# First row tile of a fused graph-attention kernel: mask moved from TensorE to the common path, quarter loads, loops written out

## The chip, the cores and the metric

The kernel runs on one core of a Trainium2 chip. A core has five engines that run their own instruction queues and meet at semaphores: TensorE (PE in the profile; its weight loads are PEld), VectorE (DVE), ScalarE (ACT), GpSimd (POOL) and SyncE (SP), which here only issues DMA transfers. The metric is the device time of one launch in microseconds (us). The kernel before took a median of 482.97 us in 3 runs (482.79 to 483.24).

## What is computed

Layer norm of x plus a graph attention over x. x has 4096 rows of 128, adj is 4096 x 4096 int32. The helper below is called as `layernorm(x + attention(x, adj, W, b))`.

```python
hw = hidden[None, :, :] * W[:, None, :]
e = jnp.einsum('knd,md->knm', hw, hidden) + b[:, None, None]
e = jax.nn.leaky_relu(e, negative_slope=0.2)
alpha = jnp.where(adj == 1, e[0], -9e15)
alpha = jnp.where(adj == 2, e[1], alpha)
...
alpha = jax.nn.softmax(alpha, axis=-1)
return alpha @ hidden
```

adj as drawn holds only 0 and 1, so one head of the four is used on the fast path. The kernel keeps a general path behind a flag that it computes at the end; it does not run for these inputs.

## The kernel before, in words

**Tiling.** The 4096 rows are 32 row tiles of 128; a pair `j` is two row tiles. Each row tile is worked in four chunks of 1024 columns (`c` = 0 to 3, "quarters"), and each chunk in two units of 512, so a tile has `UNITS` = 8 steps and a pair 16 steps `r`. Every engine runs the same list of steps, and a lag (`MASKED_LAG`, `RELU_LAG`, `EXP_LAG`, `T_LAG`, ...) says how many steps after the score matmuls of a unit its own part comes. The order of work on an engine is thus written out by hand by the order of calls in its `pair` function; there is no planner.

**Set-up.** x comes in four quarters (L299). PE transposes each (`make_xT`, L443) into two slots of PSUM, `set_up_ps`. ACT and DVE split the transposed x, the transposed x times the weight, and x itself into two fp16 parts each: the high part on ACT (`xT_high` L617, `xwT_high` L627, `x_high` L634), the low part on DVE (`split_xT` L777, `split_xwT` L786, `do_x_low` L794). Parts of quarters 2 and 3 are interleaved with the first row tile, at the steps named in the `pair` functions (L738 to L744, L1018 to L1033).

**A row tile on the common path** (tiles 1 to 31 before). PE makes scores of a unit with three fp16 matmuls (L470, L471, L479). POOL turns the int32 adjacency of a chunk into an additive mask (`make_mask`, L362). DVE adds the mask to the scores of a chunk, writes `probs` and keeps the running maximum `chunk_max` (`do_masked`, L877, counted by `masked_ready`). ACT makes the leaky part with a Relu from `probs` (`do_relu`, L679); POOL adds it back for chunks 0 to 2 (`leaky`, L368), DVE for chunk 3 (`do_last_leaky`, L890). DVE forms the shift from the maximum (`do_max`), ACT the exponentials (L705). PE transposes them (L521), ACT and DVE split them into fp16 parts (`do_high` L716, `do_low` L830), PE multiplies them with x (`mix_unit`, L548 and L550), and the tail of a tile normalizes and stores.

**The first row tile before** (`HEAD` = 1). PE adds the mask with a matmul by a bf16 identity (L504), so PSUM holds masked scores; ACT takes the Relu straight from PSUM (`do_head_relu`, L661), DVE adds both and takes the maximum in one pass (`do_head_masked`, L845), and one small operation gives the shift (`do_head_max`, L858). POOL makes only masks for this tile. PE reaches the scores of tile 1 at step 8 of pair 0 and the first transposes of tile 0 at step 11; the scores of chunk 3 of tile 1 stand at step 14 and wait for the second `do_masked` of tile 1, which stands at step 12 of DVE behind `split_xwT(3)` and the first `do_low`.

**Queues.** SP issues all loads on one queue in program order: x quarters 0 and 1, the first half of adjacency tile 0, x quarters 2 and 3, then three more halves (L299 to L304). Later tiles are one transfer each. PE, ACT and DVE write out two pairs and the drain and run the others in a hardware loop (`over_pairs`, L251); POOL and SP have loops of their own.

## Time and profile before

| | before |
|---|---|
| median of 3 runs | 482.97 us (482.79 to 483.24) |
| profiled execution, its time | 482.95 us |
| its span, first to last instruction | 481.1 us |
| PE busy | 464.2 us (96%) |
| DVE busy | 434.5 us (90%) |
| ACT busy | 438.5 us (91%) |
| POOL busy | 394.5 us (82%) |
| instructions | 12945 |

The busy time of PE is that of matmuls, which overlap; their ends are modelled. In the views below a line begins with the start of an instruction in us from the start of the span and its duration; "x8" means eight of the kind in a row; in square brackets stands how long the engine had been idle before it and what ended that. Durations of neighbours on DVE and ACT overlap a little, so the step from start to start is some 0.08 us shorter than the duration.

### The profile page before, as it was taken

To read this page: it belongs to the slowest core of one execution; us is meant where nothing else is said; L and a number is where in the kernel's file an instruction comes from. 1 tells how busy PE (TensorE), PEld (TensorE's weight loads), DVE (VectorE), ACT (ScalarE), POOL (GpSimd) and SP (SyncE) were. 2 spreads that over 40 slices of the span, in tenths; PEclk is the share of its full clock that TensorE was granted. 3 is DMA by queue.
4 is the path that set the end of the run, shared out by engine and by line. 5 is a ranking of instruction groups with operands and counts; after the bars stand their busy time and mean duration, and the time that the engine had idled before them with its cause. 6 is when DMAs were issued, how large, how long until landed. Compare 5 with 4: busy or idle time off the path is not lost.

```text
span 481.1 us, 12945 instructions
## 1 busy us (share of the span) xinstructions
PE 464.2 (96%) x3891; PEld 359.5 (75%) x3891; DVE 434.5 (90%) x859; ACT 438.5 (91%) x558; POOL 394.5 (82%) x327
## 2 busy tenths in 40 slices
PE   6889999999999999999999999999999999999984
PEld 5457777777777777777777777777777777777773
DVE  5989999999999999999999999999999999999984
ACT  5898999999999999999999999999999999999991
POOL 1768888988888898888889888888988888898720
PEclk9999999999999999999999999999999999999998
DMA  7954423344443334444333444333444433340000
GB/s 255 408 211 177 166 81 138 158 180 174 180 150 104 133 158 180 174 180 144 105 132 163 180 174 180 138 113 127 168 179 175 180 136 108 132 169 5 2 7 21
DMA packets 12304, 71.51 MB, mean 149 GB/s; under 512 B 1792, under 2 KB 7936, under 8 KB 7936
## 3 DMA queue, kind: packets, MB, share of 16 engines
q1 hardware_dynamic: 11616, 71.31, 39.5%
q8 instruction: 8, 0.13, 0.1%
q10 hardware_dynamic: 672, 0.00, 0.1%
q14 instruction: 8, 0.07, 0.0%
HBM read 69.21 MB, written 2.10 MB: 148 GB/s over the span
## 4 chain that ended last, share of the span: by engine, by line
PE 86%; DVE 7%; issue 3%; POOL 1%; ACT 1%; DMA 1%; POOLq 0%; DVEq 0%; ACTq 0%
PE work_ps L548 22%; PE work_ps L521 21%; PE work_ps L550 11%; PE score_ps L470 10%; PE score_ps L479 10%; PE score_ps L471 10%; DVE probT_lo L830 2%; DVE probs L877 2%; POOL probs L368 1%; DMA x<-in_x 1%; DVE xwT_lo L786 1%; DVE xT_lo L777 1%; DVE probs L845 1%; DVE xparts L794 0%; ACT xwT_hi L627 0%
## 5 line engine op out<-in xcount | busy, mean ns | idle before, releaser
L368 POOL TENSOR_TENSOR probs<-probs,relu 128x1024 f32<-128x1024 f32 x93 | 220.3, 2368 | 45.6 <-ACT relu L679 44.7
L548 PE MATMUL work_ps<-xparts,probT_hi 128*128 128x257 f16 x1024 | 196.0, 274 | 1.4 <-DVE y L937 0.6
L830 DVE SCALAR_TENSOR_TENSOR probT_lo<-work_ps,probT_hi 128x512 f16<-128x512 f32 x256 | 174.5, 682 | 23.8 <-ACT probT_hi L716 23.2
L550 PE MATMUL work_ps<-xparts,probT_lo 128*128 128x129 f16 x1024 | 184.0, 218 | 0.0
L716 ACT ACTIVATE probT_hi<-work_ps 128x512 f16<-128x512 f32 x256 | 152.4, 596 | 27.7 <-PE work_ps L521 11.1
L521 PEld LDWEIGHTS work_ps<-ident,probs 128*128 128x128 f32 x1024 | 126.7, 140 | 48.6 <-issue 1.6
L362 POOL TENSOR_SCALAR mask<-adj 128x1024 bf16<-128x1024 int32 x128 | 149.3, 1167 | 14.8 <-DMA adj<-in_adj 12.5
L521 PE MATMUL work_ps<-ident,probs 128*128 128x128 f32 x1024 | 153.4, 273 | 1.0 <-DVE probT_lo L830 1.0
L705 ACT ACTIVATE probs<-probs,shift 128x1024 f32<-128x1024 f32 x128 | 146.4, 1144 | 0.1
L679 ACT ACTIVATE relu<-probs,relu_bias 128x1024 f32<-128x1024 f32 x124 | 141.8, 1144 | 0.0
L877 DVE CUSTOM_DVE_ANT_0 probs<-score_ps,mask,chunk_max 128x1024 f32<-128x1024 f32 x93 | 118.6, 1275 | 8.1 <-issue 8.0
L548 PEld LDWEIGHTS work_ps<-xparts,probT_hi 128*128 128x128 f16 x1024 | 99.0, 97 | 14.1 <-DVE y L937 1.4
L550 PEld LDWEIGHTS work_ps<-xparts,probT_lo 128*128 128x128 f16 x1024 | 100.5, 98 | 2.7
L470 PE MATMUL score_ps<-xT_hi,xwT_hi 128*128 128x512 f16 x248 | 93.8, 378 | 3.2 <-DVE chunk_max L845 1.7
L479 PE MATMUL score_ps<-xT_hi,xwT_lo 128*128 128x512 f16 x248 | 94.0, 379 | 0.0
L471 PE MATMUL score_ps<-xT_lo,xwT_hi 128*128 128x512 f16 x248 | 93.9, 379 | 0.0
L890 DVE TENSOR_TENSOR probs<-probs,relu 128x1024 f32<-128x1024 f32 x31 | 53.6, 1727 | 0.0
L479 PEld LDWEIGHTS score_ps<-xT_hi,xwT_lo 128*128 (+1 forms) x248 | 24.2, 97 | 29.4
L877 DVE CUSTOM_DVE_ANT_0 probs<-score_ps,mask 128x1024 f32<-128x1024 f32 x31 | 37.6, 1213 | 0.0
L470 PEld LDWEIGHTS score_ps<-xT_hi,xwT_hi 128*128 (+1 forms) x248 | 23.8, 96 | 8.5 <-DVE chunk_max L845 1.9
L471 PEld LDWEIGHTS score_ps<-xT_lo,xwT_hi 128*128 (+1 forms) x248 | 24.0, 97 | 0.6
L373 POOL TENSOR_SCALAR var_eps<-mean_var 128x1 f32<-128x1 f32 x32 | 7.1, 222 | 18.1 <-DVE mean_var L946 15.5
(67 smaller groups left out, 195.1 us busy)
## 6 DMA issues: line engine op xcount, KB each, us to landing
adj<-in_adj SPq DMA_DIRECT2D x30, 2048.0 KB, 7.3
adj<-in_adj SPq DMA_DIRECT2D x4, 1024.0 KB, 12.9
x<-in_x SPq DMA_DIRECT2D x4, 512.0 KB, 8.5
out<-normed SPq DMA_DIRECT2D x32, 64.0 KB, 1.5
w_col<-in_L_gnn_W ACTq DMA_DIRECT2D x1, 2.0 KB, 4.6
b_all<-in_L_gnn_b ACTq DMA_DIRECT2D x1, 2.0 KB, 6.6
```

The lines of the kernel that those rows point to most:

```text
L362: nc.gpsimd.tensor_scalar(in_blocks(mask[:, s, cols]), in_rows(adj[:, s, cols]), -1.0, BIG, ALU.add, ALU.mult).then_inc(mask_ready, 1)
L368: nc.gpsimd.tensor_tensor(part, part, relu[:, c % 2, :], ALU.add).then_inc(leaky_ready, 1)
L470: nc.tensor.matmul(out, xwT_hi[:, rows], xT_hi[:, cols], start=True, stop=False)
L471: nc.tensor.matmul(out, xwT_hi[:, rows], xT_lo[:, cols], start=False, stop=False)
L479: nc.tensor.matmul(out, xwT_lo[:, rows], xT_hi[:, cols], start=False, stop=True)\
L521: last = nc.tensor.transpose(trans_ps[:, g % 3, P * k:P * k + P], probs[:, off % 2, m:m + P], ident[:, :])
L548: nc.tensor.matmul(mixed_ps[:, 0:2 * D + 1], hi, xparts[:, m, 0:2 * D + 1], start=(m == 0), stop=False, skip_group_check=True)
L550: last = nc.tensor.matmul(mixed_ps[:, D:2 * D + 1], lo, xparts[:, m, D:2 * D + 1], start=False, stop=(m == TILES - 1), skip_group_check=True)
L705: nc.scalar.activation(part, part, ACT.Exp, bias=shift[:, s:s + 1], scale=1.0 / SCORE_SCALE).then_inc(probs_ready, 1)
L716: nc.scalar.activation(probT_hi[:, g % 4, :], trans_ps[:, g % 3, :], ACT.Copy, scale=PROB_SCALE).then_inc(high_ready, 1)
L830: nc.vector.scalar_tensor_tensor(out=probT_lo[:, g % 4, :], in0=trans_ps[:, g % 3, :], scalar=PROB_SCALE, in1=probT_hi[:, g % 4, :], op0=A ...
L877: nc.vector.tensor_tensor_reduce(out=probs[:, s, HALF * c:HALF * c + HALF], in0=score_ps[:, c % 2, :], in1=mask[:, s, HALF * c:HALF * c + ...
```

## The change

Five things. (1) `HEAD` becomes 0: the first row tile takes the common path. The mask matmuls on PE and the three head functions go; `do_masked`, `do_relu`, `leaky`, `do_last_leaky` and `do_max` now run for tile 0 too. (2) The first two adjacency tiles come in quarters, each with its own semaphore, and the first quarter of tile 0 is issued ahead of the second x quarter. (3) PE, ACT and DVE write out all 16 pairs and the drain. (4) The warm-up of PE is eight fp32 matmuls instead of ten transposes, and four more follow the transposes of x quarter 0. (5) Parts of the set-up move to later steps: `x_high(2)`, `xwT_high(1)`, `do_x_low(2)` and `split_xwT(1)` leave the prologue, and `x_high(3)`, `do_x_low(3)` stand elsewhere.

```diff
-        WARM_UP = 10
-        HEAD = 1
+        WARM_UP = 8
+        KEEP_WARM = 4
+        HEAD = 0
...
+        def written_out(pair, drained=2):
+            for j in range(PAIRS + drained):
+                pair(j)
...
+            def begin_adj(s, c):
+                cols = slice(HALF * c, HALF * c + HALF)
+                sp.dma_start(adj[:, s, cols], adj_rows[s, :, 0, cols])\
+                    .then_inc(adj_begun[s][c] if c < QUARTERS - 1 else adj_loaded[s], 16)
             for c in range(QUARTERS):
                 sp.dma_start(x[:, n * c:n * c + n, :], x_rows[:, n // 2 * c:n // 2 * c + n // 2, :, :]).then_inc(x_loaded[c], 16)
-                if c == 1:
-                    sp.dma_start(adj[:, 0, 0:N // 2], adj_rows[0, :, 0, 0:N // 2]).then_inc(adj_begun[0], 16)
-            sp.dma_start(adj[:, 0, N // 2:N], adj_rows[0, :, 0, N // 2:N]).then_inc(adj_loaded[0], 16)
-            sp.dma_start(adj[:, 1, 0:N // 2], adj_rows[1, :, 0, 0:N // 2]).then_inc(adj_begun[1], 16)
-            sp.dma_start(adj[:, 1, N // 2:N], adj_rows[1, :, 0, N // 2:N]).then_inc(adj_loaded[1], 16)
+                if c < 2:
+                    begin_adj(0, c)
+            for c in range(2, QUARTERS):
+                begin_adj(0, c)
+            for c in range(QUARTERS):
+                begin_adj(1, c)
...
-                if first(i, 2) and c < 2:
-                    pool.wait_ge(adj_begun[s], 16)
+                if first(i, 2) and c < QUARTERS - 1:
+                    pool.wait_ge(adj_begun[s][c], 16)
...
             for k in range(WARM_UP):
-                nc.tensor.transpose(score_ps[:, 1, 0:P], ident[:, :], ident[:, :])
+                nc.tensor.matmul(score_ps[:, 1, 0:P], ident[:, :], ident[:, :], start=True, stop=True)
             make_xT(0)
+            for k in range(KEEP_WARM):
+                nc.tensor.matmul(score_ps[:, 1, 0:P], ident[:, :], ident[:, :], start=True, stop=True)
             make_xT(1)
...
                 for out, cols in halves:
-                    nc.tensor.matmul(out, xwT_hi[:, 0:P], xT_lo[:, cols], start=False, stop=False)
-                if c == 0:
-                    pe.wait_ge(ident_mask_ready, 1)
-                pe.wait_ge(mask_ready, c + 1)
-                for out, cols in halves:
-                    nc.tensor.matmul(out, ident_mask[:, :], mask[:, 0, cols], start=False, stop=True)\
+                    nc.tensor.matmul(out, xwT_hi[:, 0:P], xT_lo[:, cols], start=False, stop=True)\
                         .then_inc(scores_ready, 1)
...
-            over_pairs(pe, pair, peeled=2)
+            written_out(pair)
...
             xT_high(1)
-            x_high(2)
-            xwT_high(1)
-            def do_head_relu(j, r):
...
+                if first(i) and c == 0:
+                    act.wait_ge(bias_ready, 3)
                 act.wait_ge(masked_ready, q + 1)
...
+                    if isinstance(j, int) and j == 0 and r == 2:
+                        xwT_high(1)
                     if isinstance(j, int) and j == 0 and r in (3, 5):
                         xT_high(2 + r // 4)
-                    if isinstance(j, int) and j == 0 and r == 7:
-                        x_high(3)
-            over_pairs(act, pair, peeled=2)
+                    if isinstance(j, int) and j == 0 and r in (5, 7):
+                        x_high(r // 2)
+            written_out(pair)
...
             split_xT(1)
-            do_x_low(2)
-            split_xwT(1)
...
-                    do_head_masked(j, r)
...
+                    if isinstance(j, int) and j == 0 and r == 3:
+                        split_xwT(1)
                     if isinstance(j, int) and j == 0 and r in (4, 6):
                         split_xT(r // 2)
-                    if isinstance(j, int) and j == 0 and r == 8:
-                        do_x_low(3)
+                    if isinstance(j, int) and j == 0 and r in (8, 10):
+                        do_x_low(r // 2 - 2)
...
-                    do_head_max(j, r)
...
-            over_pairs(dve, pair, peeled=2)
+            written_out(pair)
```

## Rows read from the trace of the kernel before

**Rows 1.** Windows: us; busy us (instructions) of PE, PEld, DVE, ACT, POOL; PEclk; DMA

```profile
24.00:36.00 12.00, 10.19 (x75) 6.98 (x76) 10.56 (x17) 11.01 (x14) 7.86 (x7) 1.00 0.55 212
...
200.00:250.00 50.00, 50.00 (x428) 39.02 (x426) 46.29 (x98) 47.55 (x62) 45.07 (x38) 1.00 0.38 143
```

**Rows 2.** Timeline of PE in the loop: start, duration, engine, line, operation, idle

```profile
112.25 0.38 PE L470 MATMUL score_ps<-xT_hi,xwT_hi 128*128 128x512 f16 x1
...
114.00 0.38 PE L470 MATMUL score_ps<-xT_hi,xwT_hi 128*128 128x512 f16 x1
```

**Rows 3.** Timeline of PE in the first 40 us

```profile
1.56 2.40 PE L449 MATMUL score_ps<-ident 128*128 128x128 f32 x10 [1.56 <-POOL ident L347]
5.18 1.97 PE L443 MATMUL work_ps<-ident,x 128*128 128x128 f32 x8 [1.22 <-DMA x<-in_x]
8.39 1.97 PE L443 MATMUL work_ps<-ident,x 128*128 128x128 f32 x8 [1.25 <-DMA x<-in_x]
...
13.57 1.20 PE L443 MATMUL work_ps<-ident,x 128*128 128x128 f32 x8
...
20.56 0.60 PE L499 MATMUL score_ps<-xT_lo,xwT_hi 128*128 128x512 f16 x2
...
24.73 0.39 PE L470 MATMUL score_ps<-xT_hi,xwT_hi 128*128 128x512 f16 x1 [1.39 <-DVE chunk_max L845]
...
30.24 0.39 PE L470 MATMUL score_ps<-xT_hi,xwT_hi 128*128 128x512 f16 x1 [0.65 <-DVE chunk_max L877]
...
34.43 0.38 PE L470 MATMUL score_ps<-xT_hi,xwT_hi 128*128 128x512 f16 x1
...
36.19 0.38 PE L470 MATMUL score_ps<-xT_hi,xwT_hi 128*128 128x512 f16 x1
```

**Rows 4.** Waits of PE from 30 to 100 us: total, times, longest

```profile
PE score_ps L470 <- DVE chunk_max L877: 1.1, 2, 0.7
```

**Rows 5.** Timeline of DVE in the first 30 us

```profile
6.67 1.22 DVE L794 SCALAR_TENSOR_TENSOR xparts<-x,xparts 128x1024 f16<-128x1024 f32 x1
8.50 1.22 DVE L777 SCALAR_TENSOR_TENSOR xT_lo<-work_ps,xT_hi 128x1024 f16<-128x1024 f32 x1 [0.62 <-ACT xwT_hi L640]
...
10.02 1.22 DVE L794 SCALAR_TENSOR_TENSOR xparts<-x,xparts 128x1024 f16<-128x1024 f32 x1
...
21.66 1.81 DVE L794 SCALAR_TENSOR_TENSOR xparts<-x,xparts 128x1024 f16<-128x1024 f32 x1
...
28.90 1.27 DVE L877 CUSTOM_DVE_ANT_0 probs<-score_ps,mask,chunk_max 128x1024 f32<-128x1024 f32 x1
```

**Rows 6.** One line of the kernel, L877 on DVE: idle time before it, times

```profile
  issue: 8.0, 28
```

**Rows 7.** Timeline of POOL in the first 30 us

```profile
11.02 2.28 POOL L362 TENSOR_SCALAR mask<-adj 128x1024 bf16<-128x1024 int32 x2 [8.99 <-DMA adj<-in_adj]
16.37 2.23 POOL L362 TENSOR_SCALAR mask<-adj 128x1024 bf16<-128x1024 int32 x2 [3.08 <-DMA adj<-in_adj]
...
21.23 3.21 POOL L362 TENSOR_SCALAR mask<-adj 128x1024 bf16<-128x1024 int32 x2 [0.18 <-DMA adj<-in_adj]
...
28.69 2.36 POOL L368 TENSOR_TENSOR probs<-probs,relu 128x1024 f32<-128x1024 f32 x1 [3.65 <-ACT relu L679]
```

**Rows 8.** Timeline of ACT in the first 25 us

```profile
8.37 1.06 ACT L634 ACTIVATE xparts<-x 128x1024 f16<-128x1024 f32 x1
...
22.65 2.11 ACT L627 ACTIVATE xwT_hi<-work_ps,w_scaled 128x1024 f16<-128x1024 f32 x2
```

**Rows 9.** Timeline of DVE, two leaky passes of chunk 3

```profile
40.47 1.21 DVE L890 TENSOR_TENSOR probs<-probs,relu 128x1024 f32<-128x1024 f32 x1
...
67.83 1.76 DVE L890 TENSOR_TENSOR probs<-probs,relu 128x1024 f32<-128x1024 f32 x1
```

**Rows 10.** Windows at the end, columns as in rows 1

```profile
474.00:476.00 2.00, 0.15 (x2) 0.00 (x0) 1.35 (x5) 0.00 (x0) 0.00 (x1) 1.00 0.15 41
...
478.00:479.00 1.00, 0.00 (x0) 0.00 (x0) 0.00 (x0) 0.00 (x0) 0.00 (x0) 0.55 0.34 90
```

More of the change, by code:

```diff
@@ L149, in graph_attention @@
         xwT_split = sem("xwT_split")
-        adj_begun = [sem(f"adj_begun{s}") for s in range(2)]
+        adj_begun = [[sem(f"adj_begun{s}{c}") for c in range(QUARTERS - 1)] for s in range(2)]
         bias_ready = sem("bias_ready")
@@ L644, in _ @@
             xT_high(1)
-            x_high(2)
-            xwT_high(1)
-            def do_head_relu(j, r):
-                off, u = back(r, HEAD_RELU_LAG)
-                i = 2 * j + off
-                if u % 2 or not first(i, HEAD) or not exists(i):
-                    return
-                c = u // 2
-                q = QUARTERS * i + c
-                if q == 0:
-                    act.wait_ge(bias_ready, 3)
-                act.wait_ge(scores_ready, 2 * q + 2)
-                if q >= 2:
-                    act.wait_ge(masked_ready, q - 1)
-                nc.scalar.activation(relu[:, c % 2, :], score_ps[:, c % 2, :], ACT.Relu,
-                                     bias=relu_bias[:, :], scale=KINK).then_inc(relu_ready, 1)
             def do_relu(j, r):
@@ L732, in pair @@
                 for r in range(2 * UNITS):
-                    do_head_relu(j, r)
                     do_high(j, r)
@@ L832, in do_low @@
                     .then_inc(low_ready, 1)
-            def do_head_masked(j, r):
-                off, u = back(r, HEAD_MASKED_LAG)
-                i = 2 * j + off
-                if u % 2 or not first(i, HEAD) or not exists(i):
-                    return
-                c, s = u // 2, off % 2
-                q = QUARTERS * i + c
-                dve.wait_ge(relu_ready, q + 1)
-                if c:
-                    dve.wait_ge(masked_ready, q)
-                nc.vector.tensor_tensor_reduce(
-                    out=probs[:, s, HALF * c:HALF * c + HALF], in0=score_ps[:, c % 2, :], in1=relu[:, c % 2, :],
-                    scale=1.0, scalar=chunk_max[:, s, c - 1:c] if c else -3e38, op0=ALU.add, op1=ALU.max,
-                    accum_out=chunk_max[:, s, c:c + 1]).then_inc(masked_ready, 1)
-            def do_head_max(j, r):
-                off, u = back(r, HEAD_MASKED_LAG + 6)
-                i = 2 * j + off
-                if u or not first(i, HEAD) or not exists(i):
-                    return
-                s = off % 2
-                dve.wait_ge(masked_ready, QUARTERS * i + QUARTERS)
-                nc.vector.tensor_scalar(shift[:, s:s + 1], chunk_max[:, s, QUARTERS - 1:QUARTERS], -1.0 / SCORE_SCALE,
-                                        None, ALU.mult).then_inc(shift_ready, 1)
             def do_masked(j, r):
```

## The prediction

> **What bounds the kernel now.** I read the windows first, then each engine's timeline of the first 40 us, then what ended PE's idle time. In a late window PE is busy all 50 of 50 us while DVE, ACT and POOL each rest for some 2.5 us or more [rows 1], and one step with a score group, four transposes and four pairs of mix matmuls takes 1.75 us from start to start [rows 2]. So TensorE sets the pace there. The head is different: between 24 and 36 us PE is busy 10.2 of 12 us [rows 1]. Its last long wait there ends at 30.24 us: the score group of step r=14 (tile 1, last chunk) waits 0.65 us for `chunk_max`, the second masked pass of tile 1 on DVE [rows 3]. Over the 70 us from 30 on, PE waits 1.1 us in two pieces, that 0.65 among them [rows 4], and then not until the tail. So I treat the end as this one start (30.24) plus a constant, and the question is where the change puts it. DVE reaches that pass with no gap: it runs on from 8.50 to past 30 us (in the views its idle shows only before 8.50) and starts the pass at 28.90 [rows 5]. **In the head DVE is the bound**, PE waits for it.
>
> The profiled execution took 482.95 us (span 481.1, so 1.85 around it), 0.02 below the median 482.97 of the three runs; sums below are made on 482.95.
>
> **What costs nothing.** *Mask matmuls:* eight leave PE. Their width is that of L499, whose two take 0.6 us, 0.43 up to the next start [rows 3]; with two at the slower clock that is about 2.2 us of PE time. It all lies where PE waits for DVE, so 0; without that cover it would be a gain of 2.2. *Written out:* PE's step is 1.76 us in the already written-out pairs (34.43 to 36.19) and 1.75 in the loop (112.25 to 114.00) [rows 2, 3]: 0 per tile. DVE does lose time in the loop, 8.0 us over 28 passes, 0.29 us per tile, ended by "issue" [rows 6]; PE is full there, so it is spare time, worth 0 to 0.3 once in the tail. I take 0.1. *Warm-up:* no row shows an fp32 matmul that is not a transpose. One costs at least a transpose's 0.24 us (2.40 for ten), and at twice that eight end at 5.4 us, 0.2 after x quarter 0 is there (5.18) [rows 3]. The eight transposes of an x quarter took 1.97 us cold, and 1.20 where only the first was cold [rows 3], so about 1.0 warm. PE now works from 1.56 almost without rest, so I expect the faster level from somewhere in 5 to 9 us, and count on it: x transposes done at 6.2, not 7.15 (5.18 plus 1.97). DVE cannot use more than 0.70 of that, as its own first split of xparts runs to 7.80 (6.67 plus 1.13) [rows 5]; the bounds are -0.70 and +0.2, I take -0.70. The four keep-warm matmuls run before x quarter 1 is there: 0, at worst 0.7 where it is early.
>
> **The DVE ledger up to the pass that starts at 28.90.**
>
> 1. *Start:* first split at 7.80 instead of 8.50: -0.70.
> 2. *x quarter 1 lands later.* An adjacency quarter (0.5 MB) stands ahead of it. x quarter 1 landed at 8.39 [rows 3], and the next 1 MB at 11.02 [rows 7], so 0.5 MB is 1.3 us: x quarter 1 at 9.7 (8.4 if the small early packets were the brake, 10.4 if they slow it once more). Behind that wait on ACT stand `x_high(1)` (1.06 us [rows 8]), then `xwT_high(0)` and `xT_high(1)`; on DVE, free at 9.32, `x_low(1)` (10.02 before [rows 5]) starts at 10.78. Idle +1.46.
> The steps of DVE then follow at 1.06 to 1.20 us (durations of 1.14 to 1.28 that overlap by 0.08): `split_xwT(0)` 11.91, `split_xT(1)` 12.97, pass 0 14.10, `split_xwT(1)` 15.33, pass 1 16.53, `split_xT(2)` 17.73, pass 2 19.60, `split_xT(3)` 20.80, pass 3 22.66, with the waits of the next item in them.
>
> 3. *Masked passes 2 and 3 of tile 0.* The order puts each right behind the split of xT that its own scores still need: split, two PE matmuls (0.6 us [rows 3]), pass. Before, the head relu and another DVE step lay between. Idle 0.7 twice: +1.39, and 0.1 at `split_xwT(1)`.
> 4. *Relu now waits for the masked pass*, where before it read PSUM ahead of it. Queued behind the relu of chunk 3 on ACT are `xwT_high(2)` and `(3)`, then the exps; DVE's `split_xwT(2)` waits for the first. The masked pass of chunk 3 is done at 23.94 (22.66 plus 1.28), then relu 1.04 and `xwT_high(2)` 1.11 (2.11 for two [rows 8]): 26.17, where DVE, after `x_low(2)` and the max operations, is free at 25.5. Idle +0.67. Before, both were at 22.65, under the DVE work.
> 5. *New DVE work:* the last leaky pass of tile 0, 1.21 us unhindered [rows 9], 1.13 from start to start; two max operations and a sum where one shift was, about +0.25. `x_low(2)`, `x_low(3)` and `split_xwT(1)` only move. `x_low(3)` took 1.81 before, next to POOL masks, against 1.22 for `x_low(1)` [rows 5, 7]; counted bare here it gives -0.60.
>
> Sum: -0.70 + 1.46 + 1.49 + 0.67 + 1.13 + 0.25 - 0.60 = **+3.7 us**. The pass starts at 32.6, PE's r=14 group at 33.9.
>
> 6. *DVE and POOL on the same memory.* An `x_low` pass and the leaky pass both read two tensors from SBUF. At 21.66 such a pass took 1.81 instead of 1.22 us and the two POOL masks beside it 3.21 instead of 2.28 [rows 5, 7]; the leaky pass takes 1.76 at 67.83, beside a mask, against 1.21 at 40.47 [rows 9]. So each waits for the other's instruction to end. In the new head POOL has no rest: the fourth mask of tile 0 follows its quarter, which lands with the same bytes ahead of it, so at 16.37 as before [rows 7]; then leaky(0,0), mask(1,0), leaky(0,1), mask(1,1), leaky(0,2), mask(1,2), mask(1,3) at 2.36 [rows 7] and 1.15: 17.5, 19.9, 21.0, 23.4, 24.5, 26.9, 28, 29.3 without hindrance. `x_low(2)` (23.9) meets mask(1,1) and waits 0.7, nearly all inside item 4's idle; `x_low(3)` (28.5) meets mask(1,2) and waits 0.7; the leaky pass waits 0.1 behind the small max copy or 1.2 behind mask(1,3). Bounds 0 and 2.0; I take **+0.9**.
>
> The Trainium skill's page "SBUF — State Buffer", section "SBUF: two separate sides", has the pair of ports shared by DVE and GpSimd held for a whole instruction by whoever starts first. By that rule a pass that meets a leaky add waits for the rest of it, and the sum is nearer the upper bound of item 6. The trace agrees: in both rows with a wait the loss is about what was left of the other's instruction.
>
> If x quarter 1 lands at 8.4 after all, little is won: relu of chunk 3 also waits for leaky(0,1) (its relu buffer), done at 23.4 on POOL, so item 4 starts at 23.5 instead of 24.0. POOL's chain alone (23.4, then 1.04, 1.11, and on DVE 1.20, 1.14, 1.13, 1.13, 1.20, 0.60, 1.28) gives 33.2, which is +3.0; it falls to +2.5 only if the fourth adjacency quarter is 0.5 earlier.
>
> **Forecast:** 482.95 + 3.7 + 0.9 - 0.1 = 487.4 us (span 485.6), slower by 0.9%. Its own range is 485.0 (POOL's chain at +2.5, tail -0.3, rounded) to 488.8 (item 6 at 2.0, x at 10.4).
>
> **Rivals.**
>
> *TensorE falls back to its slower level in the head.* By the same adding up PE rests from 25.5 to 28.2, and again from 30.5 to 32 or more, with some 2.5 us of work in nine. In the trace of before a rest of 1.39 us (to 24.73) left it at the faster level [rows 3]; at the end PE stops soon after 474 and the granted clock reads 0.55 from 478 to 479 [rows 10], which is the lower level, 1.2 GHz. For it: little work for long. Against it: no single rest as long as that final one. Price: at half speed from 33.9 on, for about as long as PE worked cold from 8.39 until its transposes were quick at 13.57 ([rows 3], 5 us, half of it lost, less what other waits hide): +2.0, so 489.4. The Trainium skill's page "TensorE: Matmul & The Clock Gate", section "Why this matters for your kernels", warns of rests between bursts of matmuls, since the clock falls with them. By that rule this rival would be what happens if the rests are long enough. Chance 0.14.
>
> *Faster: the loop's cost was on the path.* DVE's 0.29 us per tile, or PE's own branch, would go from 28 tiles. If PE's pace followed it whole, 8.0 us go and the time is 482.95 + 4.5 - 8.0 = 479.4. It decides from 0.16 us per tile, where 28 tiles outweigh 4.5. For it: the 8.0 us [rows 6]. Against it: the step of PE is as long in the written-out pairs as in the loop. Chance 0.05.
>
> *The head is no later: about 483.* The floor of DVE's work with no idle at all is 7.80 + 21.15 = 28.95, against 28.90 before; so even a perfect new order gives nothing back, and the time would be 483.0. For it: the engines may overlap more than I have them. Against it: POOL's chain. Chance 0.05. That also says why faster needs the loop: the head holds more DVE work than before.
>
> **How the numbers follow.** Forecast 0.70, slower clock 0.14, loop 0.05, no later 0.05; 0.06 is left for what I do not see (straight code starving an engine of instructions, say; the four written-out tiles of before show no such rest), mostly on the slow side. What a measurement here can tell from no change is 0.2%, about 1 us. Faster 0.06, same 0.06, slower 0.88. The range takes the forecast's own and the clock's: 485.0 to 490.0; outside are the loop, no later, and most of the rest.
>
> **What would show it.** Item 2: x quarter 1's transposes on PE near 9.7. Item 3: DVE idle near 0.7 ahead of two masked passes, ended by PE. Item 4: `xwT_high(2)` at about 25 instead of 22.65, the first exp at about 27. Item 6: `x_low` or leaky passes longer than 1.5 us in the head. The sum: PE's r=14 group starts at 34 to 35 and PE is full from there, with 1.75 us per step. Wrong if that group starts before 32, if DVE rests less than 2 us in the head, or if PE's step in the tiles after 70 us is not 1.75.

## The result, and the profile after

| | before | after |
|---|---|---|
| median of 4 runs each | 482.96 us (482.79 to 483.24) | 491.42 us (491.26 to 492.04) |
| ratio | | 1.0177 (95%: 1.0159 to 1.0195) |
| profiled execution: time, span | 482.95, 481.1 us | 491.26, 489.4 us |
| PE's group of step r=14 starts | 30.24 us | 36.07 us |
| from there to PE's next group | 2.44 us | 4.09 us |
| last normalized row, start (DVE) | 476.91 us | 484.31 us |
| from there to the end of the span | 4.19 us | 5.09 us |
| mean granted clock of TensorE | 0.997 | 0.987 |

The kernel is slower by 8.5 us, 3.9 us more than forecast in the profiled run (491.26 against 487.4). The middle of the table says where the span's 8.3 us lie: 5.83 in the head, 1.65 right behind it, and 0.90 behind the last row; the stretch between gives 0.08 back. The last normalized row, before and after:

```profile
476.91 0.35 DVE L952 TENSOR_SCALAR normed<-y,mean_var,rstd 128x128 f32<-128x128 f32 x1 [1.11 <-POOL rstd L376]
```

```profile
484.31 0.35 DVE L917 TENSOR_SCALAR normed<-y,mean_var,rstd 128x128 f32<-128x128 f32 x1 [1.10 <-POOL rstd L388]
```

Windows of the kernel after (columns as in [rows 1], to which the first two answer):

```profile
24.00:36.00 12.00, 7.11 (x29) 3.42 (x27) 11.34 (x16) 9.10 (x11) 10.65 (x8) 0.86 0.46 172
200.00:250.00 50.00, 50.00 (x431) 39.19 (x429) 47.41 (x90) 47.24 (x61) 43.76 (x36) 1.00 0.44 167
...
30.00:31.00 1.00, 1.00 (x4) 0.42 (x3) 1.00 (x1) 0.97 (x3) 0.81 (x1) 0.50 0.06 16
...
35.00:36.00 1.00, 0.00 (x0) 0.00 (x0) 1.00 (x3) 0.58 (x1) 1.00 (x2) 1.00 0.95 410
...
37.00:38.00 1.00, 1.00 (x7) 0.88 (x6) 1.00 (x2) 0.22 (x2) 0.72 (x1) 0.50 0.09 33
...
40.00:41.00 1.00, 1.00 (x9) 0.68 (x8) 0.00 (x0) 0.00 (x0) 0.70 (x1) 1.00 0.00 0
```

In the late window nothing has changed: PE is full. Between 24 and 36 us it works 7.11 us instead of 10.19. Look at PEclk, the figure third from the end: twice, shortly after PE has taken up work again, the granted clock goes to 0.50, the lower level of 1.2 GHz (30 to 33 and 37 to 40 us). Before, no window of the head reads below 1.00. That reading does not show the slow start of PE before, though: the transposes at 8.39 took 1.97 us and those at 13.57 took 1.20 [rows 3], with 1.00 in the windows of both. So the falls are told below by the durations of matmuls too.

Timeline of PE after, against [rows 3], and two groups of the tiles behind, against [rows 2]:

```profile
1.56 3.79 PE L461 MATMUL score_ps<-ident 128*128 128x128 f32 x16 [1.56 <-POOL ident L359]
5.14 1.39 PE L455 MATMUL work_ps<-ident,x 128*128 128x128 f32 x8
...
10.46 1.09 PE L455 MATMUL work_ps<-ident,x 128*128 128x128 f32 x8 [3.04 <-DMA x<-in_x]
...
29.52 0.88 PE L530 MATMUL work_ps<-ident,probs 128*128 128x128 f32 x4 [2.84 <-ACT probs L698]
30.20 0.63 PE L484 MATMUL score_ps<-xT_hi,xwT_hi 128*128 128x512 f16 x1
...
36.07 0.39 PE L484 MATMUL score_ps<-xT_hi,xwT_hi 128*128 128x512 f16 x1 [1.13 <-DVE chunk_max L842]
...
37.73 0.42 PE L557 MATMUL work_ps<-xparts,probT_hi 128*128 128x257 f16 x1
...
40.16 0.38 PE L484 MATMUL score_ps<-xT_hi,xwT_hi 128*128 128x512 f16 x1
...
41.25 0.27 PE L557 MATMUL work_ps<-xparts,probT_hi 128*128 128x257 f16 x1
...
112.71 0.38 PE L484 MATMUL score_ps<-xT_hi,xwT_hi 128*128 128x512 f16 x1
...
114.47 0.38 PE L484 MATMUL score_ps<-xT_hi,xwT_hi 128*128 128x512 f16 x1
```

x quarter 1 is there at 10.46 (8.39 before), r=14 starts at 36.07, the step of later tiles is 1.76 (1.75 before). The 4.09 us from 36.07 to 40.16 hold the same work as the 2.44 us from 30.24 to 32.68 before, where the next group is this line:

```profile
32.68 0.38 PE L470 MATMUL score_ps<-xT_hi,xwT_hi 128*128 128x512 f16 x1
```

A score matmul takes 0.63 us at 30.20 and 0.38 at 40.16, a mix matmul 0.42 at 37.73 and 0.27 at 41.25.

Timeline of DVE after, against [rows 5] and, for the leaky pass, [rows 9]:

```profile
7.88 1.23 DVE L771 SCALAR_TENSOR_TENSOR xT_lo<-work_ps,xT_hi 128x1024 f16<-128x1024 f32 x1
...
11.53 1.22 DVE L788 SCALAR_TENSOR_TENSOR xparts<-x,xparts 128x1024 f16<-128x1024 f32 x1 [2.04 <-ACT xparts L643]
...
14.87 1.21 DVE L842 CUSTOM_DVE_ANT_0 probs<-score_ps,mask 128x1024 f32<-128x1024 f32 x1
...
20.59 1.28 DVE L842 CUSTOM_DVE_ANT_0 probs<-score_ps,mask,chunk_max 128x1024 f32<-128x1024 f32 x1 [0.84 <-PE score_ps L513]
...
23.86 1.28 DVE L842 CUSTOM_DVE_ANT_0 probs<-score_ps,mask,chunk_max 128x1024 f32<-128x1024 f32 x1 [0.84 <-PE score_ps L513]
...
27.36 1.28 DVE L780 SCALAR_TENSOR_TENSOR xwT_lo<-work_ps,w_scaled,xwT_hi 128x1024 f16<-128x1024 f32 x1 [0.55 <-ACT xwT_hi L636]
...
29.70 2.18 DVE L788 SCALAR_TENSOR_TENSOR xparts<-x,xparts 128x1024 f16<-128x1024 f32 x1
31.81 1.21 DVE L855 TENSOR_TENSOR probs<-probs,relu 128x1024 f32<-128x1024 f32 x1
...
34.74 1.27 DVE L842 CUSTOM_DVE_ANT_0 probs<-score_ps,mask,chunk_max 128x1024 f32<-128x1024 f32 x1
```

The brackets are the rests of DVE, which sets the pace here: 2.04, 0.84, 0.84, 0.55, together 4.27 us, where before it ran from 8.50 on to that pass without one. The last line is the pass for which r=14 waits, 5.84 later than [rows 5]. Timelines of POOL (against [rows 7]) and of ACT (against [rows 8]):

```profile
25.19 3.32 POOL L380 TENSOR_TENSOR probs<-probs,relu 128x1024 f32<-128x1024 f32 x1
...
29.69 1.11 POOL L374 TENSOR_SCALAR mask<-adj 128x1024 bf16<-128x1024 int32 x1
```

```profile
25.18 1.15 ACT L672 ACTIVATE relu<-probs,relu_bias 128x1024 f32<-128x1024 f32 x1 [1.17 <-DVE chunk_max L842]
26.24 2.10 ACT L636 ACTIVATE xwT_hi<-work_ps,w_scaled 128x1024 f16<-128x1024 f32 x2
```

POOL's leaky add takes 3.32 instead of some 2.35 where DVE's split of x had started 0.13 earlier (25.06), and DVE's split at 29.70 takes 2.18 instead of 1.22 where POOL's mask had started 0.01 earlier (29.69). Two lines of the profile's page (the costliest groups) answer to [rows 6] and [rows 9]:

```profile
L842 DVE CUSTOM_DVE_ANT_0 probs<-score_ps,mask,chunk_max 128x1024 f32<-128x1024 f32 x96 | 122.5, 1276 | 3.8 <-PE score_ps L513 1.7
...
L855 DVE TENSOR_TENSOR probs<-probs,relu 128x1024 f32<-128x1024 f32 x32 | 60.1, 1878 | 0.0
```

The 8.0 us of "issue" are gone, and the time did not follow: spare time of an engine that is not the bound there.

### The profile page after: what moved, and what is told of

Same layout as the page of the kernel before. It is cut to its first block, busy times and chain, and to the rows that moved or that the text cites. A ratio compares the mean times of both kernels' runs of the same rounds, so it can differ in the third digit from the quotient of the medians.

```text
span 489.4 us, 11555 instructions
## 1 busy us (share of the span) xinstructions
PE 464.9 (95%) x3897; PEld 361.2 (74%) x3897; DVE 443.9 (91%) x862; ACT 439.5 (90%) x558; POOL 401.2 (82%) x330
## 4 chain that ended last, share of the span: by engine, by line
PE 86%; DVE 7%; issue 3%; DMA 2%; ACT 1%; SPq 0%; DVEq 0%; POOLq 0%; POOL 0%
PE work_ps L557 22%; PE work_ps L530 21%; PE work_ps L559 11%; PE score_ps L484 10%; PE score_ps L493 10%; PE score_ps L485 10%; DVE probs L842 2%; DMA x<-in_x 2%; DVE probT_lo L822 2%; DVE xparts L788 1%; DVE probs L855 1%; DVE xwT_lo L780 0%; DVE xT_lo L771 0%; ACT probT_hi L709 0%; PE score_ps L513 0%
## 5 line engine op out<-in xcount | busy, mean ns | idle before, releaser
L380 POOL TENSOR_TENSOR probs<-probs,relu 128x1024 f32<-128x1024 f32 x96 | 228.6, 2382 | 48.1 <-ACT relu L672 47.3
L374 POOL TENSOR_SCALAR mask<-adj 128x1024 bf16<-128x1024 int32 x128 | 146.4, 1143 | 13.5 <-DMA adj<-in_adj 11.0
L672 ACT ACTIVATE relu<-probs,relu_bias 128x1024 f32<-128x1024 f32 x128 | 146.0, 1141 | 2.4 <-DVE chunk_max L842 2.3
L842 DVE CUSTOM_DVE_ANT_0 probs<-score_ps,mask,chunk_max 128x1024 f32<-128x1024 f32 x96 | 122.5, 1276 | 3.8 <-PE score_ps L513 1.7
L855 DVE TENSOR_TENSOR probs<-probs,relu 128x1024 f32<-128x1024 f32 x32 | 60.1, 1878 | 0.0
L493 PEld LDWEIGHTS score_ps<-xT_hi,xwT_lo 128*128 128x128 f16 x248 | 24.3, 98 | 29.7 <-issue 0.6
L842 DVE CUSTOM_DVE_ANT_0 probs<-score_ps,mask 128x1024 f32<-128x1024 f32 x32 | 38.9, 1214 | 0.0
L484 PEld LDWEIGHTS score_ps<-xT_hi,xwT_hi 128*128 128x128 f16 x248 | 24.0, 97 | 6.4 <-DVE chunk_max L842 2.3
L485 PEld LDWEIGHTS score_ps<-xT_lo,xwT_hi 128*128 128x128 f16 x248 | 24.2, 97 | 0.8
```

Of the source, the lines that this page charges most:

```text
L374: nc.gpsimd.tensor_scalar(in_blocks(mask[:, s, cols]), in_rows(adj[:, s, cols]), -1.0, BIG, ALU.add, ALU.mult).then_inc(mask_ready, 1)
L380: nc.gpsimd.tensor_tensor(part, part, relu[:, c % 2, :], ALU.add).then_inc(leaky_ready, 1)
L484: nc.tensor.matmul(out, xwT_hi[:, rows], xT_hi[:, cols], start=True, stop=False)
L485: nc.tensor.matmul(out, xwT_hi[:, rows], xT_lo[:, cols], start=False, stop=False)
L493: nc.tensor.matmul(out, xwT_lo[:, rows], xT_hi[:, cols], start=False, stop=True)\
L842: nc.vector.tensor_tensor_reduce(out=probs[:, s, HALF * c:HALF * c + HALF], in0=score_ps[:, c % 2, :], in1=mask[:, s, HALF * c:HALF * c + ...
```

## The experiments

Each ran beside the kernel before (483 us) on one chip. "r=14" is the start of that group on PE in the profiled run (30.24 before, 36.07 after), "end stretch" the time from the start of the last normalized row to the end of the span (4.19 and 5.09).

### One part at a time, on the kernel before

**Straight code.**

```diff
-            over_pairs(pe, pair, peeled=2)
+            written_out(pair)
...
```

(the same on ACT and DVE). 

> The kernel before with one part of the change alone: TensorE, ScalarE and VectorE write out all pairs. Theory: nothing per tile (step 1.75 to 1.76 us), at most some of the 0.9 us that the stretch behind the last store grew by in the kernel after: 482.9 to 483.9. Rival A: the loop cost something on the path (VectorE's 8.0 us of 'issue'): below 482.4. Rival B: straight code takes more than 1 us (instruction fetches): above 484.

Measured: 482.83 us, ratio 0.9998 (0.9989 to 1.0007), r=14 at 30.23, end stretch 4.19. Straight code by itself costs nothing and gives nothing; the 8.0 us were not on the path.

**Warm-up.**

```diff
-        WARM_UP = 10
+        WARM_UP = 8
+        KEEP_WARM = 4
...
-                nc.tensor.transpose(score_ps[:, 1, 0:P], ident[:, :], ident[:, :])
+                nc.tensor.matmul(score_ps[:, 1, 0:P], ident[:, :], ident[:, :], start=True, stop=True)
             make_xT(0)
+            for k in range(KEEP_WARM):
+                nc.tensor.matmul(score_ps[:, 1, 0:P], ident[:, :], ident[:, :], start=True, stop=True)
```

> The kernel before with one part of the change alone: fp32 matmuls as warm-up and four keep-warm matmuls. Theory: x transposes of quarter 0 end 0.3 to 0.7 us earlier and VectorE's first split of the transposed x starts at 8.1 to 8.5 instead of 8.50; as VectorE is the bound of the head, up to 0.4 us come off: 482.5 to 483.0. Rival A (the forecast's item 1): the whole 0.70 comes through: 482.2 to 482.3. Rival B: the keep-warm matmuls stand in the way of x quarter 1: above 483.3.

Measured: 483.20 us, 1.0003 (0.9994 to 1.0012), r=14 at 30.55. DVE's first split of the transposed x started at 8.40, 0.10 earlier, and then waited 0.43 us at 13.76 for ScalarE's split of x quarter 2, which started at 12.67 (12.32 before) behind a wait for the load. Neither the theory's gain nor rival A's came: an earlier start of VectorE was worth nothing here, where a later input of it comes by DMA.

**Quarter loads.**

```diff
-                if c == 1:
-                    sp.dma_start(adj[:, 0, 0:N // 2], adj_rows[0, :, 0, 0:N // 2]).then_inc(adj_begun[0], 16)
+                if c < 2:
+                    begin_adj(0, c)
...
```

> The kernel before with one part of the change alone: the first two adjacency tiles in quarters, the first quarter ahead of the second x quarter. Theory: x quarter 1 comes some 2 us later (10.4 instead of 8.39), VectorE's second split of x starts near 11.5 instead of 10.02, and as VectorE then runs without a rest this reaches the end: 484.2 to 484.8. Rival: the earlier first mask starts the masked passes of tile 0 earlier and gives it back: within 0.3 of before.

Measured: 483.44 us, 1.0011 (1.0002 to 1.0020), r=14 at 30.66. x quarter 1 came at 9.95, and DVE's second split at 11.02 instead of 10.02; but POOL's masks ended earlier, so `do_x_low(3)` took 1.22 instead of 1.81 and gave 0.59 back. The time lies between the ranges of theory and rival, and each mechanism shows: about 1.0 lost, 0.6 won.

**Set-up order.**

```diff
-            x_high(2)
-            xwT_high(1)
...
+                    if isinstance(j, int) and j == 0 and r == 2:
+                        xwT_high(1)
```

(with the other moves of the change). 

> The kernel before with one part of the change alone: the set-up order (x_high(2), xwT_high(1), do_x_low(2), split_xwT(1) out of the prologue, x_high(3) and do_x_low(3) later). Theory: on VectorE, the bound of the head, do_x_low(2) moves but still lies ahead of the second masked pass of tile 1, as does do_x_low(3); the same work is in the way and the time stays: 482.5 to 484. Rival: the order costs by itself, one to two us, and explains what the other parts leave of the 8.5 us (5.7 + 0.5 + 0.3 - 0.1 = 6.4 so far): 484 to 485.5.

Measured: 485.05 us, 1.0040 (1.0027 to 1.0053), r=14 at 32.36: the rival. Timeline of DVE:

```profile
14.44 1.23 DVE L843 CUSTOM_DVE_ANT_0 probs<-score_ps,relu 128x1024 f32<-128x1024 f32 x1 [1.01 <-ACT relu L659]
...
21.12 1.28 DVE L843 CUSTOM_DVE_ANT_0 probs<-score_ps,relu,chunk_max 128x1024 f32<-128x1024 f32 x1 [0.72 <-ACT relu L659]
22.33 2.12 DVE L794 SCALAR_TENSOR_TENSOR xparts<-x,xparts 128x1024 f16<-128x1024 f32 x1
```

The moves take the splits out of the gaps in which they had lain; DVE now rests 1.01 and 0.72 us, and both splits of x still stand ahead of the pass that PE waits for.

**The common path for tile 0.**

```diff
-        HEAD = 1
+        HEAD = 0
...
```

> The kernel before with one part of the change alone: the first row tile on the common path (HEAD = 0), nothing else. Theory: this part carries most of the loss, 3 to 5 us, by GpSimd's leaky adds of tile 0 in the middle of its masks, ScalarE's relu behind the last masked pass and VectorE's extra leaky pass, and with it the fall of the granted clock between 28 and 40 us: 486 to 488.5. Rival: without the late x quarter VectorE and GpSimd fit the extra work in: below 484.5.

Measured: 488.65 us, 1.0118 (1.0102 to 1.0133), r=14 at 35.93. This is the part that costs most: 5.7 us alone, of the 8.5 of all five. The theory was wrong on the clock, in the profiled run at least. PE in this kernel:

```profile
19.36 1.03 PE L492 MATMUL score_ps<-xT_hi,xwT_hi 128*128 128x512 f16 x2 [2.15 <-ACT xT_hi L612]
...
31.23 0.63 PE L516 MATMUL work_ps<-ident,probs 128*128 128x128 f32 x4 [2.84 <-ACT probs L702]
...
35.93 0.39 PE L470 MATMUL score_ps<-xT_hi,xwT_hi 128*128 128x512 f16 x1 [1.12 <-DVE chunk_max L874]
```

At 19.36 two matmuls take 1.03 us (granted clock 0.50 from 20 to 22), and DVE's third masked pass waits 1.73 us for PE there, so some of the 5.7 may be the clock's, at another place than expected; not all of it need come through, as the next pass (25.57) waits 0.85 us for POOL's mask. The rest of 2.84 us before 31.23 is as long as in the kernel after, and the clock stayed at 1.00.

### Two parts together, and the change without one

**Common path and set-up order** on the kernel before. 

> The kernel before with two parts of the change: the first row tile on the common path and the set-up order; loads, loops and warm-up as before. Theory: the order lets tile 0 start its masked passes some 1.5 us earlier than in the common path alone (pass 0 at 15.92 us there), so 1 to 2 us of its 5.7 come back: 486.6 to 487.6, and the rest of the kernel after comes from x quarter 1 that lands late (1 to 1.5) and from the clock (1.65). Rival: the order brings nothing or costs: 488.5 or more.

Measured: 487.85 us, 1.0102 (1.0089 to 1.0117), r=14 at 35.12. The order, a loss of 2.1 us on its own, gives 0.8 back here, since it is made for this path: pass 0 starts at 13.39 instead of 15.92. The theory had 1 to 2 us and at most 487.6. PE in this kernel:

```profile
28.82 1.09 PE L516 MATMUL work_ps<-ident,probs 128*128 128x128 f32 x4 [3.48 <-ACT probs L700]
...
35.12 0.39 PE L470 MATMUL score_ps<-xT_hi,xwT_hi 128*128 128x512 f16 x1 [0.67 <-DVE chunk_max L872]
...
37.56 0.38 PE L470 MATMUL score_ps<-xT_hi,xwT_hi 128*128 128x512 f16 x1
```

The clock is at 0.50 from 28 to 34 us here too, and costs nothing that shows: DVE runs without a rest from 26.67 to its pass at 33.78, PE waits for DVE at 35.12 all the same, and at the faster level again it is at its next group 2.44 us later. From here to the kernel after it is 3.57 us: r=14 is 0.95 later, where the split of x quarter 1 starts at 11.53 instead of 10.07, the stretch behind r=14 is 1.65 longer and the end stretch 0.89.

**The mask on TensorE again**, all other parts as after.

```diff
-        HEAD = 0
+        HEAD = 1
...
```

> The kernel after, with the mask of the first row tile on TensorE again (HEAD = 1 and its three functions); quarter loads, straight code, warm-up and set-up order as after. Theory: most of the loss comes from tile 0 on the common path, so the group of r=14 starts near 31 us, the granted clock does not fall between 28 and 40 us, and 5 to 7 us come back (484.5 to 486.5). Rival: the late x quarter or the set-up order carries the loss; then less than 3 us come back.

Measured: 485.55 us, 1.0051 (1.0038 to 1.0064), 5.9 us less than after; r=14 at 33.17, and no window from 28 to 40 us below 1.00 (10 to 14 us read 0.50 to 0.74). Time and clock are as the theory had them; r=14 is not: the theory had it near 31 us, and the set-up order and the late x quarter are still in the way.

**TensorE kept busy.**

```diff
+                if isinstance(i, int) and i == 1 and u in (2, 5):
+                    for k in range(12 if u == 2 else 10):
+                        nc.tensor.matmul(out, xwT_hi[:, 0:P], xT_hi[:, 0:BANK], start=True, stop=True)
                 nc.tensor.matmul(out, xwT_hi[:, rows], xT_hi[:, cols], start=True, stop=False)
```

> The kernel after, with 12 and 10 extra fp16 matmuls of 512 columns on TensorE, ahead of the units 2 and 5 of tile 1, into the PSUM bank that the unit writes next, so that TensorE works where it rests in the kernel after (26.7 to 29.5 and 33.6 to 36.1 us). Work is added, none is left out. Theory: the granted clock does not fall at 29 to 33 and at 37 to 40 us, and the distance from the start of the group of r=14 to the next group is 2.4 us again instead of 4.09: 1.2 to 1.7 us come back (about 489.9). Rival: the fall of the clock is hidden under what VectorE and GpSimd do anyway, or the extra matmuls cost as much as they save: within 0.3 of after.

Measured: 489.72 us (489.53 to 489.74), 1.70 less than after. PE in this kernel:

```profile
25.08 2.76 PE L486 MATMUL score_ps<-xT_hi,xwT_hi 128*128 128x512 f16 x12 [0.23 <-DVE chunk_max L845]
...
36.02 0.39 PE L487 MATMUL score_ps<-xT_hi,xwT_hi 128*128 128x512 f16 x1 [1.13 <-DVE chunk_max L845]
...
38.46 0.38 PE L487 MATMUL score_ps<-xT_hi,xwT_hi 128*128 128x512 f16 x1
```

r=14 is where it was (36.02), the next group 2.44 us later, and every window from 24 to 44 us reads 1.00. Work on PE that yields nothing makes the kernel faster: the 1.65 us right behind r=14 were the clock. From 11 to 15 us it is low in this run (0.50 to 0.75), and r=14 came no later for it.

**Loops back**, on the kernel after and on the one with the extra matmuls.

```diff
-            written_out(pair)
+            over_pairs(pe, pair, peeled=2)
...
```

> The kernel after, with the hardware loop of TensorE, ScalarE and VectorE back (two pairs written out, the rest looped); all else as after. Theory: the head sets the loss (score group of r=14 at 36.07 us against 30.24) and the long straight code costs only at the end, where the idle time of SyncE's queue ended by TensorE's queue at the last line of the block went from 2.0 to 2.9 us. Then the loops give back some 0.9 us (about 490.5), the group of r=14 stays near 36, and the step of TensorE stays at 1.75 to 1.76. Rival A: straight code also costs something spread over the tiles or in the head: 2 us or more come back. Rival B: the 0.9 us at the end has another cause: within 0.3 of after.

Measured: 489.98 us (489.48 to 490.56), 1.44 less; r=14 at 35.41, end stretch 4.16. In this profile the clock is low from 30 to 41 us and the next group comes 4.69 us later. The gain lies between the theory's 0.9 and rival A's 2, with the clock mixed in; the next pair has no fall of it behind r=14.

> The kernel after with the extra matmuls that keep TensorE busy in tile 1 (work added, none left out) and with the hardware loops back. Theory: straight code together with the common path lengthens the stretch from the start of the last normed row on VectorE to the end of the span from 4.2 to 5.1 or 5.3 us; with loops it is 4.2 again, and the time is 488.6 to 489.0 against 489.72 with straight code. Rival: the stretch has nothing to do with the loops; then the time stays at 489.5 to 489.9.

Measured: 487.92 us, 1.80 less than with straight code, more than either theory said: end stretch 4.06 instead of 5.28 (1.22), r=14 at 35.37 instead of 36.02 (0.65). The next group comes 2.44 us behind r=14, so against the looped kernel without extra matmuls (2.06 us more) the fall of the clock cost 2.25 there. The second piece of the 1.80 begins at the second x quarter. PE in the two looped kernels, first the one without extra matmuls:

```profile
9.69 1.09 PE L455 MATMUL work_ps<-ident,x 128*128 128x128 f32 x8 [2.02 <-DMA x<-in_x]
```

```profile
9.64 1.09 PE L455 MATMUL work_ps<-ident,x 128*128 128x128 f32 x8 [2.15 <-DMA x<-in_x]
```

In three kernels with straight code and the order of loads of the change it landed at 10.34 to 10.46, in three with loops at 9.64 to 9.95. So straight code, free in the kernel before, costs some 1.4 to 1.8 us in the kernel after. The x quarter is late only where the adjacency quarter stands ahead of it: with straight code it landed at 8.38 on the kernel before and at 8.29 with x first. With that quarter ahead, the DMA moved 62 to 75 GB/s from 6.5 to 7 us in the three straight kernels and 167 to 210 in the three with loops. Why, no run settles: the profile has 33 instead of 8 packets on one instruction queue, but none between 4 and 11 us, and the long end stretch (5.09 to 5.28) is found in the four kernels with straight code and the common path, not in those with one of the two (4.06 to 4.58).

**The second x quarter first**, on the kernel after and on the one with the extra matmuls.

```diff
-                if c < 2:
-                    begin_adj(0, c)
+                if c == 1:
+                    begin_adj(0, 0)
+                    begin_adj(0, 1)
```

> The kernel after, with the first adjacency quarter issued behind the second x quarter instead of ahead of it (the quarters stay). Theory: x quarter 1 is there at about 8.4 us instead of 10.44 and VectorE's second split of x starts near 10 instead of 11.53, but the first adjacency quarter comes later and the chain of GpSimd's masks and leaky adds keeps part of the loss: 0.5 to 1.5 us come back (490 to 491). Rival A: VectorE alone sets the head; then 1.5 to 2 us come back (about 489.6). Rival B: GpSimd's chain sets it alone: no change or up to 1 us worse.

Measured: 489.36 us, but single runs lie between 487.5 and 494.5, so no theory is told from this median. The profile is of the run at 487.53: x quarter 1 at 8.29, r=14 at 33.90, 2.2 earlier.

> The kernel after with the extra matmuls that keep TensorE busy in tile 1 (work added, none left out) and with the second x quarter ahead of the first adjacency quarter. Theory: with the clock held the late x quarter shows by itself: VectorE's second split of x starts near 9.7 instead of 11.4 and the group of r=14 at 34 to 35 instead of 36.02, so 1 to 2 us come off 489.72: 487.7 to 488.7, with all runs within 0.5 us. Rival: GpSimd's first mask, later now, holds the masked passes back and less than 0.6 comes off.

Measured: 489.51 us (one run at 487.66, three at 489.5 to 489.6): most runs win 0.2, the rival by its number, though not by its reason. Timelines of DVE and of POOL:

```profile
9.92 2.11 DVE L792 SCALAR_TENSOR_TENSOR xparts<-x,xparts 128x1024 f16<-128x1024 f32 x1
...
24.41 3.40 DVE L792 SCALAR_TENSOR_TENSOR xparts<-x,xparts 128x1024 f16<-128x1024 f32 x1
```

```profile
9.85 3.13 POOL L375 TENSOR_SCALAR mask<-adj 128x1024 bf16<-128x1024 int32 x2 [7.83 <-DMA adj<-in_adj]
...
24.39 2.35 POOL L381 TENSOR_TENSOR probs<-probs,relu 128x1024 f32<-128x1024 f32 x1
```

The split is ready at 9.92, but POOL's mask has begun 0.07 earlier, and at 24.41 POOL's leaky add has begun 0.02 earlier: 2.11 and 3.40 us instead of 1.22. The gain of 1.5 us goes into two collisions (0.89 + 2.18), and r=14 is at 35.98. In the profile at 487.53 the split had started at 9.65, 0.04 ahead of POOL's mask, and took 1.22, and there the gain shows; that would also fit the one run at 487.66, of which there is no profile.

### Three versions meant to beat both

**Splits of x moved on**, to where the mixing needs them (with the set-up order of the change).

```diff
-                    if isinstance(j, int) and j == 0 and r == 8:
-                        do_x_low(3)
+                    if isinstance(j, int) and j == 0 and r in (13, 15):
+                        do_x_low(r // 2 - 4)
...
```

> The kernel before with the set-up order of the change, and do_x_low(2) and do_x_low(3) moved on to steps 13 and 15 of pair 0, behind the second and third masked pass of tile 1 (the mixing of tile 0 needs them only at steps 18 and 20). Theory: if VectorE's work ahead of the second masked pass of tile 1 is the bound of the head, taking 1.14 + 1.73 us out of it brings the group of r=14 forward by 1 to 2.5 us, until POOL's masks or TensorE itself are the bound: 480.5 to 482. Rival: something else holds the head (mask arrival, ScalarE's relus) and the time stays within 0.5 of before.

Measured: 484.61 us, 1.0033 (1.0021 to 1.0045), r=14 at 30.45. The group comes 1.9 us earlier than with the order alone and still 0.2 later than before; the time is above what either side expected.

**The same with quarter loads and warm-up.**

> As the kernel above (set-up order, do_x_low(2) and do_x_low(3) at steps 13 and 15), and with quarter loads in the order x 0, x 1, adjacency quarter 0, x 2, adjacency quarter 1, x 3, then the other quarters, and with the fp32 warm-up; the mask of tile 0 on TensorE and the loops as in the kernel before. Theory: x quarters 1 and 2 land no later than before, the masks start earlier and TensorE is at its faster level by 9 us, so the group of r=14 comes 2 to 3.5 us earlier than 30.24: 479.5 to 481. Rival: TensorE then rests long enough that its clock falls, or the tail of the work on VectorE (do_x_low ahead of the low parts) gives it back: 482 or more.

Measured: 483.80 us (eleven runs at 483.3 to 484.1, one at 488.47), 1.0025 (1.0009 to 1.0042), r=14 at 29.59, 0.65 earlier than before. But the last row starts at 478.01, 1.10 later. Timelines of DVE and of PE:

```profile
30.05 1.77 DVE L804 SCALAR_TENSOR_TENSOR xparts<-x,xparts 128x1024 f16<-128x1024 f32 x1
...
34.15 2.10 DVE L804 SCALAR_TENSOR_TENSOR xparts<-x,xparts 128x1024 f16<-128x1024 f32 x1
```

```profile
36.99 0.27 PE L558 MATMUL work_ps<-xparts,probT_hi 128*128 128x257 f16 x1 [0.20 <-DVE probT_lo L838]
...
38.10 0.39 PE L480 MATMUL score_ps<-xT_hi,xwT_hi 128*128 128x512 f16 x1 [0.28 <-DVE chunk_max L885]
```

Behind r=14 the splits take 1.77 and 2.10 us beside POOL's masks, and PE, which before does not rest between 31 and 60 us, waits for a low part of the mixing (0.20) and for masked passes (0.28, and 0.55 at 48.66): from r=14 to the last row it takes 448.4 us instead of 446.7 in this version, 448.5 in the one before. With DVE at 90% in the tiles, work that was taken out of its head was not hidden behind it here.

**Quarters with x first** on the kernel before. 

> The kernel before with the first two adjacency tiles in quarters, but with the second x quarter ahead of the first adjacency quarter. Theory: x quarter 1 lands at 8.4 as before, GpSimd's masks run earlier and end before VectorE's do_x_low(3), which then takes 1.22 us instead of 1.81, so 0.3 to 0.6 us come off: 482.3 to 482.6. Rival: the eight smaller transfers push x quarter 2 or the last adjacency quarter back and nothing is won: 482.8 or more.

Measured: 483.39 us, 1.0010 (1.0001 to 1.0020), r=14 at 30.71. x quarter 1 came at 8.60, but now DVE waits 0.61 us for ScalarE's split of x quarter 2 (13.80), and `do_x_low(3)` still meets a mask (1.95). The rival held: x quarter 2 came later (12.71 at ScalarE, 12.32 before). No version tried beats the kernel before.

## Why the prediction missed

The sign was right, the size was not: 491.3 in the profiled run against 487.4. By the steps of the prediction:

- **What bounds the kernel now.** Right for the head: DVE's second masked pass of tile 1 sets r=14 in every run. The assumption that the end is this start plus a constant is a step that failed, and twice: by the clock (1.65) and by the end stretch (0.90).
- **Mask matmuls, 0.** Fits, but no run takes them alone. **Written out, 0 per tile, 0.1 in the tail.** Right on the kernel before (0.9998) and for the tail (0.08); wrong in company: 1.4 to 1.8 us.
- **Warm-up, -0.70.** PE was quick in time (the eight transposes at 5.14 took 1.39 us), the first split started 0.62 earlier (7.88), and it was worth nothing: DVE then rested 2.04 us for x quarter 1. Alone it brought 0.10 and no time. The eight matmuls stand as 16 records and ended at 5.35, against the 5.4 that the bound from twice a transpose gave.
- **Item 2, x quarter 1 at 9.7.** The step that failed in the head's sum: 10.46, above even its upper bound of 10.4; the split of it began at 11.53, not 10.78 (+0.75). With loops it is 9.64 to 9.95, so the estimate was good for a kernel with loops, and the two parts were not independent. That little would be won with x quarter 1 at 8.4 did not hold in the one profile of that order: r=14 came 2.2 us earlier (33.90).
- **Item 3, two rests of 0.7.** Found, both on PE, 0.84 each; with the passes' own steps this brings the delay from 0.75 to 1.2 at pass 3 (23.86 against 22.66).
- **Item 4.** Right in mechanism: `split_xwT(2)` waits 0.55 (0.67 forecast) for ScalarE behind its relu, at 27.36; the delay is still 1.19.
- **Items 5 and 6.** From there to the second masked pass the forecast has 6.43 + 0.9 = 7.33 us, measured 7.38. Right in size; of the collisions foreseen one came, of `x_low(3)` with a mask (2.18 instead of 1.22), while `x_low(2)` was not held up (1.24) and the leaky add beside it was.
- **The sum.** r=14 at 36.07 instead of 34.8 (33.9 and item 6): 1.3 us, of it 0.75 from item 2 and 0.45 from the rests of item 3. It lies outside the 34 to 35 that the text named. The upper end of the forecast's own range does not add up either: 482.95 + 3.7 + 2.0 - 0.1 with 0.7 for x at 10.4 is 489.2, not 488.8; the measured time is above both.
- **The rival of the clock**, chance 0.14, price 2.0. It happened; the price was 1.65, by difference and by the run with the extra matmuls (1.70). Its chance was set low because PE had come out of a rest of 1.39 us at the faster level and no rest was as long as that at the end. That was the wrong reading, and not for want of the rests, as the first was foreseen at 2.7 us: they were 2.84, then 0.76 and 1.13 us with little work between them, and the clock fell after the first and again after the last. The Trainium skill's page "TensorE: Matmul & The Clock Gate", section "Why this matters for your kernels", warns of rests between bursts of matmuls. Here the trace agrees for the kernel after (0.50 from 30 to 33 and from 37 to 40 us). The second fall behind shorter rests than 1.39 us, and the same rest of 2.84 us without a fall in the common path alone, show that it is not a matter of one rest's length only.
- **The other rivals** fell: the loop's cost was not on the path (0.9998), and the head came 5.83 later, not at the same time.

The miss of 3.9 is thus 1.65 (clock) + 1.3 (x quarter 1 and the rests behind it) + 0.9 (end stretch). The first is shown by the run with the extra matmuls; of the other two the runs show that straight code has a part in them, and not why.

## What to carry to other kernels

A constant behind the bound holds only if the clock and the end of the program are the same: where a change makes TensorE rest in pieces, price the clock as part of the forecast, and look whether TensorE or another engine is late when it falls: here a fall cost 1.65 us where TensorE was late, and nothing that shows where it waited for VectorE anyway. Parts that are free alone can cost together (straight code: 0 and 1.4 to 1.8 us), so judge a transfer's landing in the whole kernel. Work moved off the head of an engine that is 90% busy afterwards was put off here, not hidden (448.4 us for 446.7).

## What the runs showed of the hardware

Where a split of x on VectorE and a pass of GpSimd meet, the one that starts later, be it by 0.02 us, waits until the other has ended: 3.40 us at 24.41 is the rest of GpSimd's 2.35 us from 24.39 plus some 1.1 of its own, and a leaky add of 2.35 became 3.32 when it started 0.13 behind. The Trainium skill's page "SBUF — State Buffer", section "SBUF: two separate sides", describes the shared pair of ports as held by whoever starts first for the whole instruction; these rows agree. Which of the two starts first may also be why the runs of one kernel differ by 1.8 us (487.66 and 489.5); the faster of these has no profile, so that is not shown.

The granted clock read below 1.00 somewhere in the head in eight of the ten changed kernels with straight code or the common path: between 10 and 15, 14 and 19, 19 and 23, or 26 and 41 us. Its cost is measured, against a kernel in which it holds, right behind r=14 alone: 1.65 us with straight code and 2.25 with loops. Left open are the end stretch, why straight code makes the second x quarter land 0.7 us later behind an adjacency quarter, and the runs at 494 us of the kernel with x first.
